# Layers 0 and 1 of a four-layer residual network: the main product by Strassen's seven half-size products, in two passes over the tiles

**Profile.** One profiled execution on the slowest core, in us unless ns is written; L12 is line 12 of the kernel. 1 busy time (PEld: TensorE's weight loads), 2 busy tenths in 40 slices (PEclk: granted clock), 3 DMA queues, 4 the chain that ended last, 5 costly groups with the idle time before them and its releaser, 6 DMA issues. The chain is left out here.

```text
span 2418.6 us, 40494 instructions
## 1 busy us (share of the span) xinstructions
PE 2339.0 (97%) x12514; PEld 2029.6 (84%) x12515; DVE 904.8 (37%) x1771; ACT 591.6 (24%) x839; POOL 646.6 (27%) x567
## 2 busy tenths in 40 slices
PE   8967999999999999999979999999999979999999
PEld 6856888888888888888868888888888869999998
DVE  4335333333333333333121121221111137777776
ACT  3113222222222222221221111111111124444443
POOL 2003111111111111111043050414100036666665
PEclk9988999999999999999989999999999989999999
DMA  4234332232233333333344353444333357777775
GB/s 179 95 103 145 89 82 79 78 88 66 70 85 85 87 84 88 84 88 85 109 126 149 91 173 91 135 130 130 95 95 100 91 164 260 257 258 255 260 261 185
DMA packets 255898, 313.02 MB, mean 129 GB/s; under 512 B 153908, under 2 KB 177013, under 8 KB 255861
## 3 DMA queue, kind: packets, MB, share of 16 engines
q1 hardware_dynamic: 96196, 189.38, 24.6%
q10 hardware_dynamic: 154032, 105.93, 15.4%
q0 software_dynamic: 5632, 17.24, 2.1%
HBM read 203.72 MB, written 108.76 MB: 129 GB/s over the span
## 5 line engine op out<-in xcount | busy, mean ns | idle before, releaser
L1416 PE MATMUL p_x<-w_hi,x_hi 128*128 x1040 | 405.4, 390 | 13.5 <-DVE x_lo L1369 13.5
L1417 PE MATMUL p_x<-w_lo,x_hi 128*128 x1040 | 405.3, 390 | 0.0
L1418 PE MATMUL p_x<-w_hi,x_lo 128*128 x1040 | 405.1, 390 | 0.0
L1094 PE MATMUL p_out<-x_hi,m_hi 128*128 128x512 f32 x1024 | 404.9, 395 | 0.0
L1096 PE MATMUL p_out<-x_hi,m_lo 128*128 128x512 f32 x1024 | 400.0, 391 | 0.0
L1095 PE MATMUL p_out<-x_lo,m_hi 128*128 128x512 f32 x1024 | 399.7, 390 | 0.0
L1416 PEld LDWEIGHTS p_x<-w_hi,x_hi 128*128 128x128 f32 x1040 | 195.7, 188 | 54.3 <-issue 13.6
L1418 PEld LDWEIGHTS p_x<-w_hi,x_lo 128*128 128x128 f32 x1040 | 195.7, 188 | 40.6
L1417 PEld LDWEIGHTS p_x<-w_lo,x_hi 128*128 128x128 f32 x1040 | 195.7, 188 | 40.6
L1096 PEld LDWEIGHTS p_out<-x_hi,m_lo 128*128 128x128 f32 x1024 | 192.6, 188 | 41.4
L1094 PEld LDWEIGHTS p_out<-x_hi,m_hi 128*128 128x128 f32 x1024 | 193.1, 189 | 37.4
(11 more groups left out here) (296 smaller groups left out, 3852.2 us busy)
## 6 DMA issues: line engine op xcount, KB each, us to landing
x_dram<-x_out ACTq DMA_DIRECT2D x258, 256.0 KB, 3.1
x_raw<-x_dram SPq DMA_DIRECT2D x132, 256.0 KB, 2.8
x_raw<-xt_dram SPq DMA_DIRECT2D x64, 512.0 KB, 6.2
x_sb<-x_dram SPq DMA_DIRECT2D x64, 512.0 KB, 5.1
out_dram<-out_sb ACTq DMA_DIRECT2D x64, 512.0 KB, 2.8
t_raw<-kpad_dram SPq DMA_DIRECT2D x64, 384.0 KB, 3.7
t_raw<-kpad_dram SPq DMA_DIRECT2D x64, 320.0 KB, 4.5
w_raw<-w2t_dram POOLq DMA_DIRECT2D x32, 512.0 KB, 4.0
```

The source lines that it names most:

```text
L1094: pe.matmul(out, w_hi, v_hi, start=start, stop=False)
L1416: pe.matmul(out, x_hi[:, k, :], hi, start=(k == 0), stop=False)
L1417: pe.matmul(out, x_hi[:, k, :], lo, start=False, stop=False)
L1418: last = pe.matmul(out, x_lo[:, k, :], hi, start=False, stop=(k == KB - 1))
```

**Timings so far.**

| | before |
|---|---|
| median of 3 runs | 2419.77 us (2419.63 to 2420.78) |
| the profiled execution's own time | 2420.05 us |
| its span in the profile | 2418.6 us, mean granted clock 0.985 |
| PE busy | 2339.0 us (97%), 12514 matmuls |
| PEld busy | 2029.6 us (84%) |
| DVE busy | 904.8 us (37%) |
| ACT busy | 591.6 us (24%) |
| POOL busy | 646.6 us (27%) |
| DMA | 313.02 MB, mean 129 GB/s |

**Task.**

```python
def layer0(x, language_ids, W, Wr, A, B):          # W 1024x1024, 8 experts of rank 16
    base = jnp.einsum('btd,od->bto', x, W)
    logits = jnp.einsum('btd,ed->bte', x, Wr)      # plus a bias of 5 on the sequence's expert
    ...
    gates = jnp.sum(jax.nn.one_hot(topi, E) * weights[..., None], axis=-2)   # top 2, softmax
    h = jnp.einsum('btd,erd->bter', x, A)
    return base + 2.0 * jnp.einsum('bter,bte,eor->bto', h, gates, B)

def layer1(x, adapter_mapping, W, b, lora_As, lora_Bs):   # 32 adapters of rank 16, one per sequence
    base_out = jnp.einsum('bti,oi->bto', x, W) + b
    lora_h = jnp.einsum('bti,bir->btr', x, lora_As[adapter_mapping])
    return base_out + 2.0 * jnp.einsum('btr,bro->bto', lora_h, lora_Bs[adapter_mapping])

x = x + layer0(x, ...)
x = x + layer1(x, ...)
x = x + layer2(x, ...)   # one of 8 weight matrices per sequence
x = x + layer3(x, ...)   # a causal convolution over the 1024 features, one kernel per step
```

**Modification.** The main product of a tile (m01 times x, 1024 by 1024 by 512) becomes two passes over the tiles, one for each 512 output features. In a pass, the 1024 inputs, the 512 outputs and the 512 tokens are each halved, and the eight products of the quadrants become seven (Strassen's scheme in Winograd's form): P1 to P7, each of 24 matmuls with 256 columns. The combinations S1 to S4 of weight quadrants are made once per pass on VectorE, the combinations T1 to T4 of x quadrants for every tile and pass on GpSimd, and each is split into high and low parts. Sums of products are built in PSUM or are held in SBUF (s_x, s_u, s_p). The gated rank values and adapter ranks (gh) of a tile are stored to DRAM in the first pass and loaded in the second. Gates and first products are made in the first pass alone, the kernel rows of layer 3 in the second alone. x is loaded in both passes. The outputs of one pass are stored by halves of a tile's sequences. Layer 2's first weights are loaded after the last T4 instead of after the last output. Of x, B11 and B21 are the two halves of the inputs for the first 256 tokens, B12 and B22 those for the other 256.

```diff
+GROUPS = ("P2", "P1", "P5", "P6", "P3", "P7", "R11", "R12", "P4", "R22", "R21")
+M_ORDER = ("A12", "A11", "S1", "S2", "S4", "S3", "A22")
+M_USED_BY = ("P2", "P1", "P5", "P6", "P3", "P7", "P4")
+B11, B21, B12, B22 = range(4)
+T1, T2, T3, T4 = range(4)
+X_ORDER = (B21, B11, B22)
+T_LO_ORDER = (T1, T3, T2, T4)
+KH = KB // 2
+SB = TOK // 2
+OH = D // 2
...
+def quadrant(x, q):
+    return x[:, q % 2 * KH:(q % 2 + 1) * KH, q // 2 * SB:(q // 2 + 1) * SB]
...
+        t_hi = sb("t_hi", [P, 4, KH, SB], F32R)
+        m_hi = sb("m01_hi", [P, 7, KH, SB], F32R)
+        x_hi, x_lo = both(nc, "x", [P, 4, KH, SB], ctx)
+        t_lo = sb("t_lo", [P, 4, KH, SB], F32R)
+        t_raw = raw_under(nc, "t_raw", [P, 4, KH, SB])
+        m_lo = sb("m01_lo", [P, 7, KH, SB], F32R)
+        m_sum = raw_under(nc, "m_sum", [P, 7, KH, SB])
...
+        p_x = ps("p_x", [P, 2, SB])
+        p_y = ps("p_y", [P, 2, SB])
+        p_z = ps("p_z", [P, 2, SB])
+        p_w = ps("p_w", [P, 2, SB])
...
+                def store_gh(t):
+                    sp.wait_ge(g_ready, t * 2 + 2)
+                    sp.sem_inc(sp_passed, 1)
+                    sp.wait_ge(h1_ready, t * 3 + 3)
+                    sp.sem_inc(sp_passed, 1)
+                    sp.dma_start(io["gh"][bass.ds(t, 1)].rearrange("a p n c -> p (a n) c"), gh[:].bitcast(F32)
+                                 ).then_inc(gh_stored, 16)
+                def load_gh(u, t):
+                    sp.wait_ge(group_done, group(u, "R21"))
+                    sp.sem_inc(sp_passed, 1)
+                    sp.dma_start(gh[:].bitcast(F32), io["gh"][bass.ds(t, 1)].rearrange("a p n c -> p (a n) c")
+                                 ).then_inc(gh_loaded, 16)
...
+                def ahead_b(j, last=False):
+                    u = j + TILES
+                    if not last:
+                        free_b11(u)
+                        load_x(u + 1, j + 1, B11)
+                    load_b(u + 1, j, 1)
+                    if not last:
+                        free_right(u, split_b12=False)
+                        load_x(u + 1, j + 1, B12)
+                        load_x(u + 1, j + 1, B22)
+                        free_b21(u)
+                        load_x(u + 1, j + 1, B21)
+                    load_gh(u, j)
...
+                def add_t1(n, u):
+                    pool.wait_ge(x_loaded[B11], 16 * (n + 1))
+                    pool.wait_ge(x_loaded[B12], 16 * (n + 1))
+                    pool.wait_ge(group_done, group(u, "P5"))
+                    pool.tensor_tensor(t_raw[:, T1], x_raw[:, B12], x_raw[:, B11], ALU.subtract).then_inc(t_added, 1)
+                def add_t2(n, u):
+                    pool.wait_ge(x_loaded[B22], 16 * (n + 1))
+                    pool.wait_ge(group_done, group(u, "P6"))
+                    pool.wait_ge(t_added, added(n, T1))
+                    pool.tensor_tensor(t_raw[:, T2], x_raw[:, B22], t_raw[:, T1], ALU.subtract).then_inc(t_added, 1)
+                def add_t3(n, u):
+                    pool.wait_ge(group_done, group(u, "P7"))
+                    pool.tensor_tensor(t_raw[:, T3], x_raw[:, B22], x_raw[:, B12], ALU.subtract).then_inc(t_added, 1)
+                def add_t4(n, u):
+                    pool.wait_ge(x_loaded[B21], 16 * (n + 1))
+                    pool.wait_ge(group_done, group(u, "P4"))
+                    pool.wait_ge(t_added, added(n, T2))
+                    pool.tensor_tensor(t_raw[:, T4], x_raw[:, B21], t_raw[:, T2], ALU.subtract).then_inc(t_added, 1)
...
+                def step_b(j):
+                    u = j + TILES
+                    split_b(u)
+                    add_t1(u, u)
+                    add_t2(u, u)
+                    add_t3(u, u)
+                    add_t4(u, u)
+                    store_k(j)
...
+                def keep_sum(u, half, out, bank, name, users, first_block, signal):
+                    act.wait_ge(group_done, group(u, name))
+                    act.wait_ge(users, u + 1)
+                    for o in range(2):
+                        block = half * KH + first_block + o
+                        act.activation(out[:, o, :], bank[:, o, :], ACT.Identity,
+                                       bias=keep["b1"][:, block:block + 1]).then_inc(signal, 1)
+                def keep_x(u, half):
+                    keep_sum(u, half, s_x, p_x, "P1", c11_out, 0, x_kept)
+                def keep_p(u, half):
+                    keep_sum(u, half, s_p, p_y, "P5", c22_out, 2, p_kept)
+                def keep_u(u, half):
+                    keep_sum(u, half, s_u, p_x, "P6", c12_out, 0, u_kept)
+                def c21(u, half):
+                    act.wait_ge(group_done, group(u, "R21"))
+                    act.wait_ge(out_stored[0], 16 * (u + 1))
+                    for o in range(2):
+                        block = half * KH + 2 + o
+                        act.activation(stage[:, 0, :, 2 + o, :], p_x[:, o, :].rearrange("p (b n) -> p b n", n=STEPS),
+                                       ACT.Identity, bias=keep["b1"][:, block:block + 1]).then_inc(c21_out, 1)
+                def store(u, t, half, right):
+                    if right:
+                        act.wait_ge(c12_out, u + 2)
+                        act.wait_ge(c22_out, u + 2)
+                    else:
+                        act.wait_ge(c11_out, u + 2)
+                        act.wait_ge(c21_out, 2 * u + 4)
+                    act.dma_start(io["x2"][bass.ds(t * TB + right * (TB // 2), TB // 2), :,
+                                           half * KH:(half + 1) * KH, :].rearrange("b p k n -> p b (k n)"),
+                                  stage[:, right].rearrange("p b k n -> p b (k n)")
+                                  ).then_inc(out_stored[right], 16)
...
                 def waves(t):
                     act.wait_ge(k_phases, t + 1)
                     act.activation(turns[:], turns[:], ACT.Sin, bias=keep["zero"][:], scale=TWO_PI).then_inc(k_waves, 1)
                     act.activation(decay[:], decay[:], ACT.Exp, bias=keep["zero"][:]).then_inc(k_waves, 1)
...
+                def step_b(u, t, n=None, j=None):
+                    keep_x(u, 1)
+                    if n is not None:
+                        x_hi_part(n, B21, (group_done, group(u, "P2")))
+                        x_hi_part(n, B11, (group_done, group(u, "P1")))
+                    keep_p(u, 1)
+                    if n is not None:
+                        t_hi_part(n, T1)
+                    keep_u(u, 1)
+                    if n is not None:
+                        t_hi_part(n, T2)
+                        x_hi_part(n, B22, (group_done, group(u, "P3")))
+                    waves(j)
+                    if n is not None:
+                        t_hi_part(n, T3)
+                    c21(u, 1)
+                    store(u, t, 1, 0)
+                    if n is not None:
+                        t_hi_part(n, T4)
+                    store(u, t, 1, 1)
...
+                def c22_mix(u):
+                    dve.wait_ge(group_done, group(u, "P7"))
+                    dve.wait_ge(p_kept, 2 * u + 4)
+                    dve.tensor_tensor(s_p[:], p_x[:], s_p[:], ALU.add).then_inc(c22_mixed, 1)
+                def out_part(u, name, bank, kept, right, first_block, signal):
+                    dve.wait_ge(group_done, group(u, name))
+                    dve.wait_ge(out_stored[right], 16 * (u + 1))
+                    dve.tensor_tensor(stage[:, right, :, first_block:first_block + 2, :].rearrange("p b k n -> p k b n"),
+                                      bank[:].rearrange("p k (b n) -> p k b n", n=STEPS),
+                                      kept[:].rearrange("p k (b n) -> p k b n", n=STEPS), ALU.add).then_inc(signal, 1)
+                def c11(u):
+                    dve.wait_ge(x_kept, 2 * u + 4)
+                    out_part(u, "R11", p_z, s_x, 0, 0, c11_out)
+                def c12(u):
+                    dve.wait_ge(u_kept, 2 * u + 4)
+                    out_part(u, "R12", p_y, s_u, 1, 0, c12_out)
+                def c22(u):
+                    dve.wait_ge(c22_mixed, u + 2)
+                    out_part(u, "R22", p_w, s_p, 1, 2, c22_out)
...
+                def step_b(u, n=None, j=None):
+                    if n is not None:
+                        x_lo_part(n, B21)
+                        x_lo_part(n, B11)
+                    b_lo(u)
+                    k_angles(j)
+                    if n is not None:
+                        t_lo_part(n, T1, reader=T2)
+                        x_lo_part(n, B22)
+                    k_tables(j)
+                    c22_mix(u)
+                    c11(u)
+                    c12(u)
+                    if n is not None:
+                        t_lo_part(n, T3)
+                    k_take(j)
+                    c22(u)
+                    if n is not None:
+                        t_lo_part(n, T2, reader=T4)
+                        t_lo_part(n, T4)
...
+                def product(name, bank, v_hi, v_lo, start):
```

(263 more changed lines are left out.)

549 lines of the change are left out of this document (319 added, 230 removed).

**Estimate beforehand.** The prediction took TensorE's matmuls to bound the stretch that changes, with a new wait in the second pass: 2420 - 59 (matmuls) + 75 (waits at the kernel rows) + 4 (weights and start) = 2440 us, range 2385 to 2480.

**Outcome.** Run time went up by 9.4%.

The kernel with the change takes 2648.15 us (median of 4 runs, 2643.72 to 2649.21), the one before 2420.19 us in the same session: ratio 1.0939, 95% interval 1.0925 to 1.0953. It is 228 us slower.

What follows compares the result with a forecast made beforehand.

Steps and rivals of the forecast that it cites:

- Fifteen steps lose about 75 us: Second pass, kernel rows: TensorE waits at least 4.1 us for coefficients, 5 with T1 and T2, in each of fifteen steps.
- The chain that the prediction summed: From P3's end to the kernel rows: cast 1.05 us, tables and activations 3.8, VectorE 2; 6.9 against P7's 2.8 us.
- at least 4.1: Second pass: TensorE's least wait per step at the kernel rows, from the 6.9 us chain against P7's 2.8 us.
- the prediction had 0.9 us for this: Second pass: GpSimd's T1 and T2, ahead of the cast of B22, should raise the wait from at least 4.1 to 5 us.
- Vector work should otherwise stay hidden: Changed stage: vector work, like the 1 MB of gh and the second load of x, should otherwise add no time.
- the 4 us left for the start and the change of weights: Allowance of 4 us in the sum for the start and changing the weights between the passes.
- 59 us over 16 tiles, if nothing waits: TensorE's matmuls in the changed stretch: 3.7 us saved per tile, 59 us over 16 tiles, if nothing waits.
- 0.118 us for 256 columns: TensorE: cost of one 256-column matmul, read from 4 in 0.47 us; one of 512 columns costs 0.227 us.
- 20 us of loss: Whole kernel: 2420 - 59 + 75 + 4 = 2440 us; slower by over 0.2% was given 0.66.

**Why the prediction was wrong.**

- **The main cause.** The kernel became 228 us slower because TensorE waits 195 us more in the stage that changed, 120 us of it at the kernel rows of layer 3 in the second pass and nearly all of it for VectorE and ScalarE, and because it runs slower after the waits. Two things made the waits. The first is the order of the programs: a step of the second pass leaves only P7, 2.9 us of matmuls, between P3 and the kernel rows. The second is that GpSimd's new additions, four of 2.4 to 3.1 us per step, hold VectorE's instructions. With the additions cut to 32 of 1024 elements the kernel took 2492 us, with only the kernel rows moved to the end of the step 2591 us, with both 2408 us against 2420 us before. So the two together account for the whole loss, with the one reserve that in the kernel of 2408 us T1 to T4 are not formed.
- **"Fifteen steps lose about 75 us" at the kernel rows: right in kind, mis-sized.** The forecast was 5 us per step; the wait took 8.0 us in each of fifteen steps and 120.5 us in all. The chain that the prediction summed (cast of B22, two table loads, two activations, VectorE's seven steps: 6.9 us against P7) is real. With GpSimd's long additions out of the way TensorE waited 4.1 us for it, as the prediction had it ("at least 4.1"). The rest was too small or missing. In one step read in the trace, which waited 8.3 us, the cast of B22 came 1.4 us late behind that of T2, which waited for GpSimd's addition; the prediction had 0.9 us for this. And VectorE, held by GpSimd, finished the angles of the sine 3.7 us after P7, so that ScalarE waited 2.9 us for them with its table loaded; the prediction had nothing for this.
- **"Vector work should otherwise stay hidden": the step that failed.** The prediction gave no reason for it. VectorE and GpSimd were costed each by itself, and their durations are not independent. VectorE's x_lo took 1.22 us alone and up to 3.44 us when an addition of GpSimd ran. Before, GpSimd's longest instructions of the stage took 1.1 us in the mean and x_lo 1.30 us, so the costliest row of VectorE hardly showed it. Another row did: h_lo, 128x512 with both inputs in SBUF, takes 0.69 us at its shortest and took 1.46 us in most tiles, beside GpSimd's split of the adapter tensors:

```profile
535.96 1.46 DVE L973 TENSOR_TENSOR h_lo<-ranks,h_hi 128x512 fp32r<-128x512 f32 x1
535.83 1.05 POOL L803 TENSOR_SCALAR b_tile<-w_raw 64x1024 fp32r<-64x1024 f32 x1 [0.19 <-POOL b_tile L803]
```

  In the kernel after, over the whole kernel VectorE was held for 150 us more than with short additions (1363.0 against 1213.4 us busy for the same 2115 instructions). The hold and the additions' own length added 3.9 us to the kernel-row wait of fifteen steps, 2.9 us of it by the hold in the step just told. They made the first pass wait too, which the prediction had at nothing: 28 us for g_lo and 15 us for x_lo, both of which vanished when the additions were cut to few elements. With the additions moved to VectorE, all work kept, x_lo was back at 1.22 us in the mean and the kernel took 2581 us. Another 16 us for the token ranks (2.8 us before) stayed in every variant; TensorE now asks for them straight after the first products, which leaves VectorE no time. And the 4 us left for the start and the change of weights came to 15 us.
- **The clock was left out of the sum.** The granted clock of the stage fell from 0.99 to 0.91. Waits explain 195 us and the matmuls give back 45 us, so of the 223 us of the stage about 73 us are left. The trace accounts for most of it. In the stretches at the 1.2 GHz level TensorE was busy for 151.5 us of the stage, against 11.3 us before, and there matmuls of 256 columns start 0.21 us apart instead of 0.12. So of the 140 us more at that level, between 43% (by these starts) and a half (by the two levels) is lost: an estimate of 60 to 70 us. When both causes of the waits were taken away, only 20 us of busy time were left at that level and the clock was back at 0.98.
- **"59 us over 16 tiles, if nothing waits" was also too much.** It rested on 0.118 us for 256 columns, read from four matmuls. The products run at 0.120 us, so 416 matmuls per tile take 49.9 us against 52.7 us before: 2.8 us per tile, 45 us in all. The best case is small against the losses: with nearly all the new waits gone, and without forming T1 to T4, the kernel gained only 12 us (ratio 0.9951), since the remaining 26 us of added waits and some slow clock take the rest.
- **Added up.** The forecast had 20 us of loss, and it was 228. Of the difference, 45 us are the mis-sized wait at the kernel rows, 55 us the waits for g_lo, x_lo and the token ranks in the first pass, 11 us the start and the change of weights, some 73 us the clock and 14 us the smaller gain; some 10 us are small terms.

The Trainium skill, "GPSIMD Engine Reference", section 1 (Specifications), says that GpSimd's SBUF interfaces are shared with VectorE, with contention for VectorE instructions in a two-port mode or with two SBUF inputs. The traces agree: x_lo, with two inputs in SBUF, went from 1.22 to 3.31 us beside an addition, while the copy of p_gt out of PSUM ran its usual 0.68 us beside the next one. The Trainium skill, "Advanced Engine Details and Errata", section VectorE Performance Modes, says that GpSimd's instructions and VectorE's of a two-port mode block each other. One-input instructions on SBUF were held here too (2.76 us instead of 0.68 us for three additions of a scalar), but no trace shows in which mode they ran.

**What to carry to other kernels.**

Before moving work to GpSimd, count what VectorE will do at the same moments: each long GpSimd instruction can hold VectorE to its end, so cost the pair together, in order of time. When matmuls are cut into a shorter step, list for each thing that TensorE consumes what its producer waits for and how many matmuls now lie between; a busy share of 50% says nothing about that. And ask early what the best case is worth: 7/8 of the products in half-size matmuls gave 2.8 us of 64.4 us per tile, which one wait of 3 us takes back.

**What the runs showed of the hardware that was not expected.**

- The hold is all or nothing, whatever the size of the instruction held. In the stage that changed, 89 VectorE instructions on SBUF alone (MAX8 and index search apart) began while one of GpSimd's additions ran. 87 of them ended after it, each form by a nearly fixed time (x_lo 1.08 to 1.10 us, the 64x512 splits of adapter tensors 0.55 us). The other two had begun 0.02 us after the addition and took their usual 1.22 us, and there the addition was the one that took longer (3.49 us, where the shortest of its line took 2.36 us). In the first pass of the kernel after, a subtraction of 128x4 elements took 1.68 us instead of 0.17 us, until GpSimd's addition had ended, while MAX8 instructions and those reading PSUM beside the same kind of addition kept their 0.17 and 0.69 us:

```profile
425.00 0.17 DVE L1300 MAX8 top<-lg 128x8 f32<-128x8 f32 x1
...
425.58 1.68 DVE L1303 TENSOR_TENSOR wt<-top 128x4 f32<-128x4 f32 x1
...
435.37 3.31 DVE L1223 TENSOR_TENSOR x_lo<-x_raw,x_hi 128x1024 fp32r<-128x1024 f32 x1 [0.39 <-ACT x_hi L1039]
438.61 0.68 DVE L1326 CAST gh<-p_gt 128x512 fp32r<-128x512 f32 x1
439.32 0.69 DVE L1328 TENSOR_TENSOR gh<-p_gt,gh 128x512 fp32r<-128x512 f32 x1
```

```profile
424.84 2.41 POOL L977 TENSOR_TENSOR t_raw<-x_raw,t_raw 128x1024 f32<-128x1024 f32 x1
...
435.20 2.41 POOL L960 TENSOR_TENSOR t_raw<-x_raw 128x1024 f32<-128x1024 f32 x1 [6.57 <-PE p_y L1547]
438.16 2.75 POOL L966 TENSOR_TENSOR t_raw<-x_raw,t_raw 128x1024 f32<-128x1024 f32 x1 [0.55 <-PE p_x L1547]
```

- VectorE's one-input instructions on SBUF were held too: three additions of a scalar to 128x128 elements took 2.76 us instead of 0.68 us.
- Waits of 1 to 2 us in the first pass were also followed by the lower clock: after idle times of 2.1 and 1.2 us the granted clock was 0.54 and 0.61 in the next two stretches of 2 us, and back at 1.00 in the third.
